# Entry of a fused attention and expert kernel: positions in the constants' transfer, another order of requests, five angle instructions on GpSimd

### What does this kernel compute?

```python
x = x + 0.5 * _L0_ffn_ref(_layernorm(x), theta, gamma1, ...)
x = x + _L0_attn_ref(_layernorm(x), Wq, Wk, Wv, ...)
x = x + 0.5 * _L0_ffn_ref(_layernorm(x), theta, gamma1, ...)

# in _L0_ffn_ref (sequence 256, width 128, 16 heads of 64, 31 experts, the best 3 of them)
xn = _rmsnorm(x, gamma1)
q, k, v = (xn @ q_w + q_b), (xn @ k_w + k_b), (xn @ v_w + v_b)
angles = jnp.arange(seq)[:, None] * theta          # sine and cosine of these turn q and k
q = _rope(q, theta)
k = _rope(k, theta)
attn = jax.nn.softmax(where(causal, q k^T * scale, -inf))
...
```

### What does the change do?

The positions are 64 more columns of the transfer of constants. The 13 first requests become 12, and the two halves of the value weights stand ahead of the second tokens and the mask. GpSimd makes the first five angle instructions, ahead of its first reciprocal root. VectorE makes the next three angle instructions ahead of normalising the first tokens, not behind. The swap matrix `neighbour` lies in a buffer that the routing uses later, and three multiplications of the zero block are left out in front of the spreading of the waves.

```diff
-    "cols": (P, 99), ...
+    "cols": (P, 99 + SEQ // 4), ...
...
-               ("theta", 1)):
+               ("theta", 1), ("pos", QUARTER)):
...
-N_ANGLES = 10
-FILL_START, FILL_SPREAD, FILL_ENTRY = 32, 8, 6
+N_ANGLES, N_WHOLE_TURNS = 10, 5
+FILL_START, FILL_SPREAD, FILL_ENTRY = 32, 5, 6
...
-        neighbour = sb("neighbour", (P, P))
+        neighbour = rest[:, :, :].rearrange("p t e -> p (t e)")[:, 0:P]
...
-        ang, pos = N_[:, 4 * QUARTER:5 * QUARTER], N_[:, 5 * QUARTER:6 * QUARTER]
+        ang, pos = N_[:, 4 * QUARTER:5 * QUARTER], W["cols"][:, COL["pos"][0]:COL["pos"][0] + QUARTER]
...
             sp.dma_start(xin[:, slots_of[0], :], x_v[:, slots_of[0], :]).then_inc(s_xin[0], 16)
-            sp.dma_start(pos, ins["pos"]).then_inc(s_first, 16)
             sp.dma_start(W["cols"][:, :], ins["cols"]).then_inc(s_first, 16)
             sp.dma_start(raw["wq"][:, 0:FIRST_COLS], ins["wq"][:, 0:FIRST_COLS]).then_inc(s_weight["wq"], 16)
             sp.dma_start(W["identf"][:, :], ins["identf"]).then_inc(s_identf, 16)
             sp.dma_start(raw["wk"][:, 0:FIRST_COLS], ins["wk"][:, 0:FIRST_COLS]).then_inc(s_weight["wk"], 16)
             sp.dma_start(to_pairs, ins["to_pairs"]).then_inc(s_spread, 16)
+            sp.dma_start(raw["wv"][:, 0:PIECE], ins["wv"][:, 0:PIECE]).then_inc(s_weight["wv"], 16)
+            sp.dma_start(raw["wv"][:, PIECE:FEAT], ins["wv"][:, PIECE:FEAT]).then_inc(s_weight["wv_rest"], 16)
             sp.dma_start(xin[:, slots_of[1], :], x_v[:, slots_of[1], :]).then_inc(s_xin[1], 16)
-            sp.dma_start(raw["wv"][:, 0:PIECE], ins["wv"][:, 0:PIECE]).then_inc(s_weight["wv"], 16)
             sp.dma_start(mask_in, ins["maskneg"]).then_inc(s_mask, 16)
-            sp.dma_start(raw["wv"][:, PIECE:FEAT], ins["wv"][:, PIECE:FEAT]).then_inc(s_weight["wv_rest"], 16)
...
+            pool.wait_ge(s_first, 16)
+            pool.tensor_scalar(ang, pos, col("theta"), None, ALU.mult).then_inc(s_angle, 1)
+            pool.wait_ge(s_angle, 1)
+            pool.tensor_scalar(turn[:, 0:QUARTER], ang, TURNS, 0.25, ALU.mult, ALU.add).then_inc(s_angle, 1)
+            pool.tensor_scalar(turn[:, QUARTER:2 * QUARTER], ang, TURNS, None, ALU.mult).then_inc(s_angle, 1)
+            pool.wait_ge(s_angle, 3)
+            pool.tensor_scalar(reduced, turn, MAGIC, None, ALU.add).then_inc(s_angle, 1)
+            pool.wait_ge(s_angle, 4)
+            pool.tensor_scalar(turn, reduced, -MAGIC, None, ALU.add).then_inc(s_angle, 1)
             rsqrt(FFN0, 0, 0)
...
             dve.wait_ge(s_xin[0], 16)
             variance(FFN0, xin, 0)
-            turned(dve.tensor_scalar(ang, pos, col("theta"), None, ALU.mult))
-            dve.tensor_scalar(turn[:, 0:QUARTER], ang, TURNS, 0.25, ALU.mult, ALU.add).then_inc(s_angle, 1)
-            turned(dve.tensor_scalar(turn[:, QUARTER:2 * QUARTER], ang, TURNS, None, ALU.mult), 2)
-            turned(dve.tensor_scalar(reduced, turn, MAGIC, None, ALU.add))
-            turned(dve.tensor_scalar(turn, reduced, -MAGIC, None, ALU.add))
-            normalised(FFN0, xin, 0)
+            turns[0] = N_WHOLE_TURNS
+            dve.wait_ge(s_angle, N_WHOLE_TURNS)
             angles = ang.unsqueeze(1).broadcast_to((P, 2, QUARTER))
             for c, src in ((TWO_PI_1, angles), (TWO_PI_2, halves(reduced)), (TWO_PI_3, halves(reduced))):
                 turned(dve.scalar_tensor_tensor(out=halves(reduced), in0=halves(turn), scalar=-c, in1=src,
                                                 op0=ALU.mult, op1=ALU.add))
+            normalised(FFN0, xin, 0)
```

More of the change, by code:

```diff
@@ L82 @@
     "identf": (P, P), "g1row": (P, P), "g2row": (P, P), "obrow": (P, P),
-    "cols": (P, 99), "rbrow": (P, SLOT), "shw2": (P, P), "rew2": (P, EXPERTS * P),
+    "cols": (P, 99 + SEQ // 4), "rbrow": (P, SLOT), "shw2": (P, P), "rew2": (P, EXPERTS * P),
 }
@@ L1128, in _ @@
             act.activation(CS[:, 0:1], half_neg[:, 0:1], ACT.Sin).then_inc(s_sin, 1)
-            act.wait_ge(s_first, 16 * 2)
+            act.wait_ge(s_first, 16)
             high_weights(FIRST_WEIGHTS[0])
@@ L2039, in retention_done @@
                 rotate(FFN1, 2)
-            dve.wait_ge(s_first, 16 * 2)
+            dve.wait_ge(s_first, 16)
             a = COL["qb"][0]
@@ L2147 @@
            "shb2": a["f_sh_b2"][:, None], "reb1": a["f_re_b1"].T, "gnw": pairs(a["r_gn_weight"]),
-           "gnb": pairs(a["r_gn_bias"]), "theta": a["f_theta"][np.arange(P) % 32][:, None]}
+           "gnb": pairs(a["r_gn_bias"]), "theta": a["f_theta"][np.arange(P) % 32][:, None], "pos": arrays["pos"]}
     cols = np.zeros((P, LOADED["cols"][1]), np.float32)
@@ L2152 @@
     arrays["cols"] = cols
+    del arrays["pos"]
     nc = bacc.Bacc("TRN2", target_bir_lowering=False, num_devices=CORES, dynamic_dma_scratch_size=1024)
```

### What did one profiled run look like?

How to read it: one execution, slowest core, us unless ns; L and a number is a source line. 1 busy time by engine, 2 the same in 40 slices (tenths; PEclk the granted TensorE clock), 3 DMA queues, 4 the chain that set the end, 5 groups by cost and what they waited for, 6 DMA issues and landing times.

```text
span 316.4 us, 6983 instructions; the slowest of 8 cores (315.5 to 316.4 us)
## 1 busy us (share of the span) xinstructions
PE 305.2 (96%) x2300; PEld 259.7 (82%) x2300; DVE 236.2 (75%) x750; ACT 227.1 (72%) x635; POOL 161.3 (51%) x256
## 2 busy tenths in 40 slices
PE   8699999999999999999999979999999999999996
PEld 8557777787799999997889968777778679999995
DVE  2798788875469958869689589978994735794773
ACT  3688778959896767636467856678885997586782
POOL 2256987986334544524149364787998633140000
PEclk9999999999999999999999999999999999999999
DMA  6893755363559089300011001112210002808930
GB/s 132 204 251 109 190 155 137 109 168 83 120 72 269 34 189 292 89 0 0 2 66 69 2 0 67 67 69 80 88 70 33 2 2 58 310 8 153 270 95 17
DMA packets 20226, 32.68 MB, mean 103 GB/s; under 512 B 3296, under 2 KB 6368, under 8 KB 20064
## 3 DMA queue, kind: packets, MB, share of 16 engines
q1 hardware_dynamic: 20192, 32.26, 37.8%
HBM read 24.25 MB, written 0.39 MB: 78 GB/s over the span
## 4 chain that ended last, share of the span: by engine, by line
PE 84%; ACT 5%; DVE 3%; DMA 2%; issue 2%; POOL 2%; SPq 1%; DVEq 0%; ACTq 0%
PE bank L1163 11%; PE scores L1163 10%; PE transposes L1447 8%; PE scores L1228 8%; PE transposes L1163 7%; PE bank L1447 7%; PE transposes L1246 6%; PE bank L1196 5%; PE bank L1259 5%; DMA G<-in_wv 2%; PE scores L1579 2%; PE bank L1260 2%; PE scores L1232 2%; ACT G L920 2%; PE bank L1443 1%
## 5 line engine op out<-in xcount | busy, mean ns | idle before, releaser
L920 ACT ACTIVATE G<-scores,negm 128x128 f32<-128x128 f32 (+1 forms) x128 | 52.2, 422 | 17.1 <-DVE negm L1842 8.7
L787 POOL TENSOR_SCALAR G<-G,rinv 128x128 f32<-128x128 f32 (+1 forms) x128 | 52.8, 432 | 13.1 <-DVE rinv L1850 13.0
L1001 ACT ACTIVATE V<-scores,c_cols 128x256 f32<-128x256 f32 x86 | 40.0, 475 | 15.1 <-PE scores L1163 14.8
L1163 PE MATMUL scores<-actH,hi_rew 128*128 128x256 f32 x84 | 35.7, 425 | 0.0
L742 POOL TENSOR_TENSOR E<-E 128x512 f32<-128x512 f32 x25 | 31.9, 1277 | 7.1 <-DMA E<-E 5.0
L1931 DVE TENSOR_TENSOR V<-V,C 128x256 f32<-128x256 f32 x68 | 32.7, 509 | 3.5 <-ACT V L1001 3.0
L1447 PE MATMUL transposes<-V,c_rew 128*128 128x256 f32 x114 | 34.1, 380 | 0.0
L1228 PE MATMUL scores<-E 64*128 64x128 f32 (+1 forms) x256 | 29.6, 350 | 0.3 <-DVE E L1760 0.3
L907 ACT ACTIVATE PT<-transposes 128x768 f32<-128x768 f32 x32 | 26.2, 819 | 3.4 <-PE transposes L1246 3.4
L1001 ACT ACTIVATE V<-transposes,c_cols 128x256 f32<-128x256 f32 x42 | 20.0, 476 | 10.4 <-PE transposes L1163 10.2
L1246 PE MATMUL transposes<-c_identf,G 128*128 128x128 f32 x192 | 26.5, 274 | 0.7 <-ACT PT L907 0.4
(11 more groups left out here) (339 smaller groups left out, 900.5 us busy)
## 6 DMA issues: line engine op xcount, KB each, us to landing
C<-gates SPq DMA_DIRECT2D x34, 256.0 KB, 9.1
E<-E SPq DMA_DIRECT2D x50, 128.0 KB, 2.1
PT<-gates SPq DMA_DIRECT2D x18, 256.0 KB, 6.8
staged<-in_rew SPq DMA_DIRECT2D x7, 256.0 KB, 7.8
c_rew<-in_rew SPq DMA_DIRECT2D x7, 256.0 KB, 4.2
c_decay<-in_decay SPq DMA_DIRECT2D x1, 1024.0 KB, 6.4
G<-G SPq DMA_DIRECT2D x8, 128.0 KB, 2.0
G<-in_wv SPq DMA_DIRECT2D x2, 256.0 KB, 6.8
```

What stands on the lines that cost most here:

```text
L787: last = pool.tensor_scalar(w, w, rinv[:, n % NPB, q, h:h + 1], 1.0, ALU.mult, ALU.mult)
L920: last = act.activation(prob[:, u % NPB, h, a:b], S[u % 2][:, h, a:b], ACT.Exp, bias=negm[:, u % 2, q, h:h + 1], scale=-1.0 if layer == FF ...
L1001: act.activation(hsb[e % NH], h_ps(e), ACT.Gelu, bias=col("shb1") if k == 0 else col("reb1", k - 1)).then_inc(h_out.sem, 1)
L1163: last = pe.matmul(dst, w if tok is None else y, y if tok is None else w, start=k == 0, stop=k == 2)
```

### How long did it take before?

| what | value |
|---|---|
| time, median of 3 runs | 318.67 us (318.18 to 318.99) |
| the profiled execution's own time | 318.19 us |
| its span (slowest core) | 316.4 us |
| spans of the 8 cores | 315.5 to 316.4 us |
| TensorE busy | 305.2 us, 96% |
| VectorE busy | 236.2 us, 75% |
| ScalarE busy | 227.1 us, 72% |
| GpSimd busy | 161.3 us, 51% |
| granted TensorE clock, mean of each core | 0.995 to 1.0 |
| chain that ended last, by engine | TensorE 84%, ScalarE 5%, VectorE 3%, DMA 2% |
| VectorE, five angle instructions (L2050 to L2054) | 6.57 to 7.68 us |
| low parts of the value weights (L1681), two of 0.69 us | at 12.07 and 13.48 us |

### What was expected?

Transfer waits and serial preparation were taken to bound the first 17 us, TensorE's full queue the rest. At best 0.8 us, likeliest 0.45, came off 318.67, giving 318.2 us, range 317.2 to 319.4.

### Did it help?

Run time stayed within half a per cent, up by 0.29%.

The changed kernel took 319.36 us (318.72 to 320.22, 16 runs) beside 318.60 us for the kernel before (317.85 to 319.25, 16 runs): ratio 1.0029, 95% interval 1.0019 to 1.0039, about 0.8 us slower. In some executions of either kernel one die runs at a lower clock and the time is some per cent longer; these are left out of all figures.

What follows compares the result with a forecast made beforehand.

Steps and rivals of the forecast that it cites:

- TensorE's work behind it only shifts.: After the first 17 us: the likeliest gain of about 0.45 us carries through to the end, TensorE's later work merely moving.
- The angles' price: At the entry: VectorE loses 1.1 us of work, GpSimd needs about 2; normalised tokens 0.3 us later, sine perhaps 0.2 earlier.
- The value weights: At the entry: the second half lands about 0.8 us sooner, near 12.0 us, and ScalarE's 0.79 us of idling can go.
- The second tokens: At the entry: they land near 11.1 to 12.5 us, VectorE reading at 11.03; late landing loses the rotation's 0.8 us gain.
- the strongest way to a slower kernel: Second tokens land at 12.5 us, VectorE's rotation starts at 14.9 instead of 14.28, and the time is 319.3 us.
- The constants: At the entry: with the positions' request merged, the constants arrive up to 0.45 us sooner.

### Why the prediction missed

The main cause of the measured outcome, 0.29% slower, is TensorE's clock at the entry. With five angle instructions on GpSimd the first normalised tokens come 1.3 us later behind the constants. TensorE has run out of its zero multiplications by then and idles 0.4 to 2.0 us, and in 15 of 16 executions at least one core goes on at half clock for nearly 7 us, which no core of the kernel before did in 32 executions. Such cores take 317.4 us in the mean, the others of the same kernel 315.4 at full clock. Filling most of that idle time with longer zero multiplications, with no instruction more and the tokens as late as in the changed kernel, brought the ratio from 1.0029 to 0.9989.

- **"TensorE's work behind it only shifts."** This is the step that failed. The prediction summed waits at one constant clock and took one core for all eight. The changed kernel's cores at full clock are about as fast as those before or a little faster (315.39 us against 315.78, 315.51 and 315.48 in three sets of executions). That 0.4 us at most is near the size forecast, but not for its reasons, as the next points show. The forecast of 318.2 us left out that the same change opens a gap on TensorE, and that the slowest of eight cores is timed: about a quarter of the core spans (31 of 128) were low enough to set 15 of 16 times.
- **The angles' price.** The estimate was 2 us on GpSimd, normalised tokens 0.3 us later and the sine 0.2 us earlier. Measured were 2.47 us for the five instructions, transposes 1.29 us later behind the constants, and the sine 0.86 us later (5.26 us behind the constants on the slowest core, 4.40 before). VectorE had spent 1.11 us on the five. The root waits behind them on GpSimd, and normalising waits on VectorE behind three more angle instructions; the prediction counted only the first. A short instruction is dear on GpSimd: 0.53 us for 128 columns, where VectorE takes 0.23. The Trainium skill, "GPSIMD Engine Reference", section 3.1, names two software dispatch steps for each GpSimd instruction and one for VectorE. The trace agrees that the instruction takes longer there, and does not show how much of that is dispatch. The angles moved alone cost 0.59%, and put back in the changed kernel they gave the ratio 0.9981 in place of 1.0029. Part of it is lateness alone: with the angles moved alone, cores at full clock took 316.20 us, and 315.78 in the kernel before beside it.
- **The value weights.** The wait of ScalarE did go, as predicted. The second half landed sooner than forecast: 6.5 us after its request at 4.1 us on the slowest core, at 10.6 us and not 12.0. But the 0.45 us to be won from it was not found: with the order of requests alone changed in the kernel before, the ratio was 1.0002 (0.9987 to 1.0017).
- **The second tokens.** They did come late for VectorE, which waited 0.2 to 2.2 us for them on 6 of 8 cores of the changed kernel. The mechanism was right, and it fits that the order alone wins nothing. It was named as the strongest way to a slower kernel, with 319.3 us; the time came out near that figure by luck and for another reason, since with the second tokens as late but the angles back on VectorE the kernel took 0.9981 of the time before.
- **The constants.** They were to arrive up to 0.45 us sooner. In the profiled executions VectorE's first instruction behind them starts at 4.55 us in the mean of the cores, 5.32 before. This may carry most of what the kernel would win, which is not shown: single cores spread from 3.3 to 5.2 us, and with the order of requests alone changed, the positions still a transfer of their own, the mean was 4.97 us. Packing alone was not tried.

On the slowest core the granted clock was 1.00 up to the end of the idle time, fell to 0.50 at 9.5 us, just after the first transposes had begun, and came back at 16.3 us, with TensorE busy all through. The Trainium skill says in "TensorE: Matmul & The Clock Gate", section "What's actually happening", that the gate's ratio is set by how busy the engine has been recently, with 1.2 and 2.4 GHz as the levels. The trace agrees in the levels and in the fall behind idle time. The length of the gap alone did not decide: in the profiled execution of the changed kernel cores fell after 1.46 and 2.04 us of idle time, and one with 1.87 us did not. Over all kernels more idle time goes with more falls, but not in step (idle time of TensorE ahead of the first transposes from one profiled execution each, core spans from all timed ones; near 0.995 a core had half clock for 3.4 us, at 0.989 for 6.8 us):

| kernel | zero multiplications ahead of the transposes, behind them | idle time, mean of 8 cores | core spans near 0.995 | at 0.989 |
|---|---|---|---|---|
| before | 32, 8 | 1.0 us | 8 of 256 | 0 |
| before, order of requests changed | 32, 8 | 0.6 us | 0 of 96 | 0 |
| before, ten multiplications more | 42, 8 | 0.2 us | 1 of 96 | 0 |
| before, angles on GpSimd | 32, 8 | 2.4 us | 24 of 96 | 43 |
| changed | 32, 5 | 1.4 us | 32 of 128 | 31 |
| changed, angles back on VectorE | 32, 5 | 0.5 us | 18 of 88 | 0 |
| changed, more multiplications | 42, 8 | 1.0 us | 5 of 96 | 1 |
| changed, 13 of them twice as long | 32, 5 | 0.5 us | 4 of 88 | 0 |

What stays open:

- With the angles back, the idle time ahead of the transposes is as short as with the order alone changed, and still 18 of 88 core spans fell for the shorter time. The three multiplications left out are the difference that suggests itself; both kernels that filled the changed kernel's idle time got more work behind the transposes too, so the share of these three in the falls of the changed kernel is not separated.
- Why a fall lasts 3.4 us on one core and 6.8 on another is not shown.
- The price of lateness at full clock is read as about 0.4 us from two pairs: the angles moved alone (316.20 against 315.78 us in the kernel before beside it), and the changed kernel with longer multiplications (315.44 against 315.51) beside the one with the angles back (315.26 against 315.78). The ratios of the last two, 0.9989 and 0.9981, do not separate them.

### What carries over to other kernels?

An engine kept busy with idle work to hold its clock is timed against the event it waits for. Whoever delays that event must lengthen the idle work with it; here longer instructions did that at less cost than more of them (0.9989 against 1.0008). Where the slowest of several cores is the metric, read the spread of the cores and the granted clock of each: a change can leave half of them as fast as before or faster and still make the kernel slower. Before work moves to an engine that looks idle, follow what stands behind it in that engine's order; here the reciprocal root behind the five angle instructions ended 3.3 us after the constants in place of 2.2.

### What did the runs show of the hardware?

- Where a transfer of instructions started while a swap transfer of 128 KB was under way, the swap took about twice its time. In the profiles of all eight kernels 17 of 512 such swaps took 3.3 to 4.3 us in place of 2.0, and in each of the 17 a transfer of instructions (16 KB) began 0.6 to 1.7 us after the swap's issue. It was always the second of two swaps issued 0.5 us apart; the first of the same pair took 1.9 to 2.4 us. On the other 47 cores it began 2.0 us or more behind the last issue, or in the pause between two pairs of swaps. This is a coincidence in time seen 17 times, not an experiment of its own.
- Ten to thirteen more instructions at TensorE's entry cost about 0.4 us some 160 us later, most likely in this way. They raised the transfers of instructions from 18 to 19 and moved the one near the swaps from between 170.1 and 174.8 us to between 166.8 and 172.0 us. In both kernels that had them, 6 of 8 cores met a slow swap; in the other six kernels one core or none did, also with the same work in longer instructions.
- The longer stretch at half clock (6.8 us) is worth 1.8 to 2.0 us of a core's span: 317.38 against 315.39 us in the changed kernel, 318.03 against 316.20 with the angles moved alone. The shorter one (3.4 us) is worth 0.7 to 0.8 us (316.90 against 316.20, 316.19 against 315.39). Part of that may be that late cores are the ones that fall.
- The landing of one 50 to 80 KB transfer at the entry differed by up to 1.9 us between the cores of one execution (3.28 to 5.22 us in the changed kernel, by VectorE's first instruction behind it).
